# A tower kernel with one more half-split pair in layer 2, its row copies on ScalarE, and its last output in three parts

## The edit

Pair 7 of layer 2 goes from kind W to kind P and is mixed: its first tile stays whole, its second is split, with half a cast on ScalarE and half a subtraction on GpSimd. The tail is used in the order 5, 6, 7 in place of 7, 5, 6. The row list is copied by ScalarE, once the low part of pair 0 of layer 1 is there, and the gather that was issued a chunk earlier now follows pair 3 of layer 1; the last of the eight follows pair 1 of layer 2. At the end, the last ReLU of the second half is done in two parts; the first half of y is a weighted sum on VectorE and one product with a column of ones, and the second half is made in two parts of 256 columns.

```diff
@@ -53,8 +53,8 @@
 
 
 
-KIND = {1: "PDWPPDWP", 2: "DPDWPPDW"}
-MIXED = {1: [], 2: [5]}
+KIND = {1: "PDWPPDWP", 2: "DPDWPPDP"}
+MIXED = {1: [], 2: [5, 7]}
 ORDER = {n: {k: [g for g in range(PAIRS) if KIND[n][g] == k] for k in "WPD"} for n in (1, 2)}
 WHOLE_TILES = {n: [g * PAIR + t for g in range(PAIRS) for t in range(PAIR)
                    if KIND[n][g] == "W" or (g in MIXED[n] and t == 0)] for n in (1, 2)}
@@ -66,7 +66,7 @@
 
 MADE = {1: list(range(PAIRS)), 2: [g for g in range(PAIRS) if g not in TAIL]}
 USE = {1: [2, 0, 1, 6, 3, 4, 5, 7], 2: [0, 1, 2, 3, 4]}
-TAIL_USE = [7, 5, 6]
+TAIL_USE = [5, 6, 7]
 
 
 
...
@@ -304,7 +303,9 @@
 
         HID1_BANKS = [[0, 3, 5, 1], [6, 7, 4, 2]]
         HID2_BANKS = [[0, 3], [5, 1]]
-        Y_BANKS = [6, 7]
+
+        Y_PARTS = [(0, COLS, 6), (COLS, COLS // 2, 7), (COLS + COLS // 2, COLS // 2, 2)]
+        half_sum = whole[0][:, 0, :]
 
         first_ids_loaded = sem("first_ids_loaded")
         ids_loaded = sem("ids_loaded")
...
@@ -467,17 +470,12 @@
             tiles_free(CHUNKS - 1, 4)
             sp.dma_start(wt2_sb, wt2.rearrange("(t p) n -> p t n", p=128)).then_inc(wt2_loaded, 16)
 
-            sp.wait_ge(y_ready, 2)
+            sp.wait_ge(y_ready, len(Y_PARTS))
             sp.dma_start(out.rearrange("b one -> one b"), y_sb).then_inc(y_stored, 16)
             sp.wait_ge(y_stored, 16)
 
         @block.gpsimd
         def _(pool):
-            def stage_rows(c, s):
-
-                nc.gpsimd.tensor_copy(rows_now[s][:, :], rows_sb[:, bass.ds(c * PER_GROUP, PER_GROUP)]
-                                      ).then_inc(rows_staged, 1)
-
             def rows_there():
                 pool.wait_ge(rows_staged, 1)
                 pool.sem_inc(rows_staged, -1)
@@ -532,39 +530,29 @@
                     gather_two(6, 1)
                     take_low(2, c, s, 4)
                     gather_two(7, 1)
+                    return
+
+                second = isinstance(c, int) and c == 1
+                fed = 0 if second else 1
+                take_low(1, c, s, 0)
+                if second:
+                    pool.wait_ge(rows_ready, 5)
                     free_buffer(1, 0)
-                    stage_rows(3, 1)
-                    return
-
-                begun = 0 if isinstance(c, int) and c <= 2 else LEAD
-                begins = 0 if isinstance(c, int) and c <= 1 else LEAD
-                take_low(1, c, s, 0)
-                if isinstance(c, int) and c == 1:
-                    rows_there()
                 take_low(1, c, s, 3)
-                fed = 2 if begins else 0
-                gather_two(begun, fed - begun if begins else 0)
+                gather_two(0, fed)
                 take_low(1, c, s, 4)
                 take_low(1, c, s, 7)
                 take_low(2, c - 1, s - 1, 5)
+                take_low(2, c - 1, s - 1, 7)
                 gather_two(fed, 3)
                 if not is_last(c):
                     take_square_low(c + 1)
                 gather_two(fed + 3, 3)
-                if three_ahead and begins:
+                take_low(2, c, s, 1)
+                gather_two(fed + 6, 2 - fed)
+                take_low(2, c, s, 4)
+                if three_ahead:
                     free_buffer(b, next_turn)
-                    stage_rows(c + 3, b)
-                take_low(2, c, s, 1)
-                if three_ahead and begins:
-                    rows_there()
-                    for n in range(LEAD):
-                        gather(b, n, gather_done[b])
-                elif three_ahead:
-                    gather_two(6, 2)
-                take_low(2, c, s, 4)
-                if three_ahead and not begins:
-                    free_buffer(b, next_turn)
-                    stage_rows(c + 3, b)
                     rows_there()
 
             pool.wait_ge(rows_ready, 1)
@@ -573,11 +561,8 @@
             pool.wait_ge(rows_ready, 2)
             for n in range(PER_GROUP):
                 gather(1, n, gather_done[1])
-            pool.wait_ge(rows_ready, 3)
-            pool.wait_ge(first_spread, 2)
+            pool.wait_ge(rows_ready, 4)
             free_buffer(0, 0)
-            stage_rows(2, 0)
-            rows_there()
             for c in range(UNROLL):
                 chunk(c, c, c // 2, (c + 1) // 2)
             with pool.Fori(1, CHUNKS // UNROLL - 1) as i:
@@ -586,6 +571,7 @@
             for c in range(CHUNKS - UNROLL, CHUNKS):
                 chunk(c, c % UNROLL, c // 2, (c + 1) // 2)
             take_low(2, CHUNKS - 1, CHUNKS - 1, 5)
+            take_low(2, CHUNKS - 1, CHUNKS - 1, 7)
 
         @block.scalar
         def _(act):
...
@@ -740,6 +726,11 @@
                 take_high(2, c, s, 4)
                 if not last:
                     keep0(c + 1, b)
+                if not (isinstance(c, int) and c + 3 >= CHUNKS):
+
+                    act.wait_ge(low["P"], number(1, c, 0) + 1)
+                    nc.scalar.copy(rows_now[b][:, :], rows_sb[:, bass.ds((c + 3) * PER_GROUP, PER_GROUP)]
+                                   ).then_inc(rows_staged, 1)
 
             act.wait_ge(first_picked, FIRST_PICKED["x"])
             nc.scalar.copy(xall[0][:, :], xps).then_inc(xall_loaded[0], 16)
...
@@ -779,11 +770,13 @@
                 for m in range(BLOCKS2):
 
                     act.wait_ge(hid2_psum, n * BLOCKS2 + m + 1)
-                    relu(hid2[:, m, n * COLS:(n + 1) * COLS], banks[:, HID2_BANKS[n][m], :],
-                         bt2_sb[:, m:m + 1]).then_inc(hid2_ready, 1)
-            for n in range(2):
+                    cols = COLS // 2 if (n, m) == (1, BLOCKS2 - 1) else COLS
+                    for a in range(0, COLS, cols):
+                        relu(hid2[:, m, n * COLS + a:n * COLS + a + cols], banks[:, HID2_BANKS[n][m], a:a + cols],
+                             bt2_sb[:, m:m + 1]).then_inc(hid2_ready, 1)
+            for n, (a, cols, bank) in enumerate(Y_PARTS):
                 act.wait_ge(y_psum, n + 1)
-                nc.scalar.copy(y_sb[:, n * COLS:(n + 1) * COLS], banks[0:1, Y_BANKS[n], :]).then_inc(y_ready, 1)
+                nc.scalar.copy(y_sb[:, a:a + cols], banks[0:1, bank, 0:cols]).then_inc(y_ready, 1)
 
         @block.vector
         def _(dve):
@@ -886,6 +879,8 @@
                 if first:
                     layer1(c, s, turn, FIRST_MADE[1][:7])
                     take_low(1, c, s, 1)
+                    dve.wait_ge(gather_done[1], 16 * PER_GROUP)
+                    first_rows(3, 1)
                     layer1(c, s, turn, FIRST_MADE[1][7:])
                 else:
                     if isinstance(c, int) and c == 1:
@@ -945,6 +940,10 @@
                     own_group[:, :].unsqueeze(2).to_broadcast([128, GROUPS, n]),
                     ALU.bitwise_and).then_inc(first_spread, 1)
 
+            def first_rows(c, s):
+                nc.vector.tensor_scalar(rows_now[s][:, :], ids_sb[:, c * PER_GROUP:(c + 1) * PER_GROUP],
+                                        base_sb, None, ALU.add).then_inc(rows_ready, 1)
+
             def layer0_first(g):
                 for t in range(PAIR):
                     dve.wait_ge(first_picked, FIRST_PICKED[g, t])
...
@@ -984,6 +985,15 @@
                 for m in range(BLOCKS1):
                     hidden1_low(n, m)
 
+            dve.wait_ge(top_loaded, TOP_LOADS * 16)
+            dve.wait_ge(hid2_ready, 1)
+            nc.vector.tensor_scalar(whole[0][:, 1, :], hid2[:, 0, 0:COLS], wt3_sb[:, 0:1], None, ALU.mult
+                                    ).then_inc(half_summed, 1)
+            dve.wait_ge(hid2_ready, BLOCKS2)
+            dve.wait_ge(half_summed, 1)
+            nc.vector.scalar_tensor_tensor(half_sum, hid2[:, 1, 0:COLS], wt3_sb[:, 1:2], whole[0][:, 1, :],
+                                           ALU.mult, ALU.add).then_inc(half_summed, 1)
+
         @block.tensor
         def _(pe):
             def contract(layer, c, s, y, pairs, first=None, last=None):
@@ -1121,12 +1131,17 @@
                                                     start=k == 0 and j == 0,
                                                     stop=k == BLOCKS1 - 1 and j == PARTS - 1)
                     last.then_inc(hid2_psum, 1)
-            for n in range(2):
-                cols = slice(n * COLS, (n + 1) * COLS)
-                pe.wait_ge(hid2_ready, (n + 1) * BLOCKS2)
-                for k in range(BLOCKS2):
-                    last = nc.tensor.matmul(banks[0:1, Y_BANKS[n], :], wt3_sb[:, k:k + 1], hid2[:, k, cols],
-                                            start=k == 0, stop=k == BLOCKS2 - 1)
+            for n, (a, cols, bank) in enumerate(Y_PARTS):
+                y = banks[0:1, bank, 0:cols]
+                if n == 0:
+                    pe.wait_ge(ones_there, 1)
+                    pe.wait_ge(half_summed, 2)
+                    last = nc.tensor.matmul(y, ones[:, :], half_sum, start=True, stop=True)
+                else:
+                    pe.wait_ge(hid2_ready, 2 * BLOCKS2 + n - 1)
+                    for k in range(BLOCKS2):
```

(16 more changed lines are left out.)

## The computation

```python
e = jnp.stack([tbl_f[ids[:, f]] for f in range(32)], axis=1)      # 1024 x 32 x 16
x0 = h = e
for i in range(3):                                                # W_i: 128 maps
    z = (x0[:, :, None, :] * h[:, None, :, :]).reshape(B, F * G, E)
    y = relu(einsum('oc,bce->boe', W_i, z) + b_i)
    x_keep, h = (y[:, :64], y[:, 64:]) if i < 2 else (y, y)
    xs.append(x_keep)
z = sum(concatenate(xs, axis=1), axis=2)                          # 1024 x 256
h = maximum(concatenate([z, dense_ctx], 1) @ W_top1 + b_top1, 0)  # 512
h = maximum(h @ W_top2 + b_top2, 0)                               # 256
y = h @ W_top3                                                    # 1024 x 1
```

## Baseline

| what | before |
|---|---|
| median of 3 runs | 944.33 us (943.47 to 944.62) |
| profiled execution, its span | 944.44 us, 942.6 us |
| PE busy (TensorE matmul) | 927.8 us, 98% |
| DVE busy (VectorE) | 896.0 us, 95% |
| POOL busy (GpSimd) | 788.6 us, 84% |
| ACT busy (ScalarE) | 613.3 us, 65% |
| idle of POOL before L498 (plow), mostly for ACT phigh L636 | 52.5 us |
| idle of POOL before L486 (gathers), mostly "issue" | 65.3 us |
| mean of one full-precision matmul instruction (whole, w_whole) | 592 ns |

### Profiler output for the unedited kernel

The page is one execution under the profiler, slowest core; times in us unless marked ns, Lnnn a source line. Parts: engine busy times, 40 slices in busy tenths (PEclk is TensorE's granted clock), DMA queues, the critical chain, the costliest instruction groups (busy, mean ns, idle before and its releaser), DMA issues.

```text
span 942.6 us, 11995 instructions
## 1 busy us (share of the span) xinstructions
PE 927.8 (98%) x3224; PEld 605.8 (64%) x3224; DVE 896.0 (95%) x831; ACT 613.3 (65%) x742; POOL 788.6 (84%) x545
## 2 busy tenths in 40 slices
PE   7999999999999999999999999999999999999999
PEld 3566666666666666666666666666666666666665
DVE  3899999999999999999999999999999999999981
ACT  4666666666766666666666667666666666666754
POOL 6889989899988989898898999889899989886620
PEclk9999999999999999999999999999999999999999
DMA  6754354455445435544543554454355445435100
GB/s 213 300 197 178 129 197 143 155 192 198 146 159 197 150 145 191 197 148 157 195 146 151 192 197 145 160 197 147 148 191 197 145 160 196 154 144 190 35 23 0
DMA packets 43311, 153.25 MB, mean 163 GB/s; under 512 B 8631, under 2 KB 21815, under 8 KB 26904
## 3 DMA queue, kind: packets, MB, share of 16 engines
q1 hardware_dynamic: 33368, 148.05, 41.9%
q0 software_dynamic: 8192, 2.11, 2.3%
q10 hardware_dynamic: 1728, 2.81, 0.9%
HBM read 148.75 MB, written 4.20 MB: 162 GB/s over the span
## 4 chain that ended last, share of the span: by engine, by line
PE 80%; POOL 5%; issue 3%; DVE 2%; ACT 1%; DVEq 0%; POOLq 0%; ACTq 0%
PE banks L1013 68%; PE banks L1026 9%; POOL plow L498 3%; POOL gathered L486 2%; PE banks L1120 1%; PE banks L1040 1%; PE banks L1032 1%; DVE pfull L823 1%; DVE whole L823 0%; POOL zsq L505 0%; DVE dlow L832 0%; PE banks L1128 0%; PE banks L1042 0%; DVE banks L823 0%; ACT phigh L636 0%
## 5 line engine op out<-in xcount | busy, mean ns | idle before, releaser
L498 POOL TENSOR_TENSOR plow<-pfull,phigh 128x1024 fp32r<-128x1024 f32 (+1 forms) x224 | 497.3, 2240 | 52.5 <-ACT phigh L636 51.0
L636 ACT CAST phigh<-pfull 128x1024 fp32r<-128x1024 f32 (+1 forms) x224 | 221.4, 988 | 138.4 <-DVE pfull L823 136.6
L486 POOL DMA_INDIRECT gathered<-in_tables,rows_now x256 | 246.3, 962 | 65.3 <-issue 58.8
L823 DVE TENSOR_TENSOR pfull<-xsh,banks 128x1024 f32<-128x1024 f32 x224 | 271.3, 1211 | 3.0 <-ACT banks L613 3.0
L1013 PE MATMUL banks<-whole,w_whole 128*128 128x512 f32 x512 | 240.6, 592 | 0.6 <-DVE whole L823 0.5
L1013 PE MATMUL banks<-phigh,w_high 128*128 128x512 f32 x416 | 215.4, 518 | 4.5 <-POOL plow L498 4.5
L636 ACT CAST dhigh<-banks 128x1024 fp32r<-128x1024 f32 x160 | 162.5, 1016 | 87.6 <-DVE banks L823 82.3
L823 DVE TENSOR_TENSOR banks<-xsh,banks 128x1024 f32<-128x1024 f32 x160 | 196.0, 1225 | 5.2 <-ACT banks L613 3.4
L832 DVE TENSOR_TENSOR dlow<-banks,dhigh 128x1024 fp32r<-128x1024 f32 x160 | 194.5, 1216 | 1.1 <-ACT dhigh L636 1.1
L1013 PE MATMUL banks<-plow,w_high 128*128 128x512 f32 x416 | 164.1, 395 | 0.0
L1013 PE MATMUL banks<-phigh,w_low 128*128 128x512 f32 x416 | 164.0, 394 | 0.0
(11 more groups left out here) (67 smaller groups left out, 681.6 us busy)
## 6 DMA issues: line engine op xcount, KB each, us to landing
xsh<-x_scratch SPq DMA_DIRECT2D x128, 1024.0 KB, 6.0
xall<-x_scratch SPq DMA_DIRECT2D x31, 256.0 KB, 3.0
gathered<-in_tables,rows_now POOLq DMA_INDIRECT x256, 5.2
x_scratch<-gathered SPq DMA_DIRECT2D x32, 128.0 KB, 1.8
xsh<-in_wt SPq DMA_DIRECT2D x2, 512.0 KB, 3.9
pfull<-in_w_split ACTq DMA_DIRECT2D x1, 768.0 KB, 4.4
pfull<-in_w_split ACTq DMA_DIRECT2D x1, 704.0 KB, 5.8
w_whole<-in_w_whole ACTq DMA_DIRECT2D x1, 320.0 KB, 6.3
```

The lines of the kernel that those rows point to most:

```text
L486: pool.indirect_dma_start(out=gathered[s][:, n * EMBED:(n + 1) * EMBED], out_offset=None, in_=tables, in_offset=bass.IndirectOffsetOnAxis( ...
L498: nc.gpsimd.tensor_tensor(plow[k][:, t, :], pfull[:, k, t, :], phigh[k][:, t, :], ALU.subtract).then_inc(low["P"], 1)
L636: nc.scalar.copy((phigh if kind == "P" else dhigh)[k][:, t, :], full).then_inc(high[kind], 1)
L823: nc.vector.tensor_tensor(dst, xsh[s % 2][:, g * PAIR:(g + 1) * PAIR, :], twice(h1 if layer == 1 else h2), ALU.mult).then_inc(made[kind], 1)
```

## A guess before measuring

TensorE bounds the kernel before, GpSimd at 27.6 us per chunk after. Chunks +4.8 us, slack -0.7, first and last chunks -0.5, end -1.3: together about +2.3, forecast 946.6 us, range 940.0 to 950.5.

## Timing with the edit

Change in run time: +1.2%.

The changed kernel takes 955.18 us, median of 4 runs (954.64 to 956.24), against 944.39 us: a ratio of 1.0121, 95% interval 1.0105 to 1.0136. It is slower, as forecast, but by 10.8 us and not by 2.3, and outside the range. The profiled execution has a span of 953.4 us, before 942.6.

The account below looks back on a forecast made before the run.

Parts of the forecast that it names:

- GpSimd comes to 27.6 us per chunk, more than TensorE's 27.27: GpSimd's steady chunk: 26.55 us of own work, plus 1.25 for the subtraction, less 0.2 for the moved row copy.
- GpSimd becomes the limit, so a chunk grows by 0.17 us: Steady chunks: GpSimd bounds, TensorE and VectorE wait for low parts; about 28 chunks with gathers at +0.17 us, +4.8 us.
- A whole tile costs TensorE 0.86 us, a split one 0.69: TensorE's matmuls: one tile per chunk becomes split, so TensorE's own chunk falls by 0.17 us to about 27.27.
- The half subtraction costs GpSimd: GpSimd in each chunk: the new split tile adds one subtraction of 512 columns, 1.25 us.
- ScalarE takes the extra cast and copy without delay: ScalarE, busy 65% of the span, was to absorb the added cast and row copy without delay.
- The shorter end saves 1.3 us: After the last ReLU: fewer and narrower full-precision instructions, 3.59 to about 2.5 us, and a shorter copy, -1.3 us.
- About 0.5 us saved in the first and last chunks, 0.7 us of slack used up once, nothing from the other parts: First chunk and last two, without gathers two ahead, save 0.5 us; some 0.7 us of slack is taken off once.
- The strongest way to the other side: GpSimd's steps pack closer, TensorE stays the limit and gains 0.17 us in 32 chunks: about 938 us; chance of faster 0.24.

## Afterwards

### Why the prediction had the direction and missed the size

The main cause of the 10.8 us is that the half subtraction of pair 7 on GpSimd lengthened a path that closes on itself over two chunks and runs through GpSimd, TensorE, ScalarE and VectorE. With pair 7 whole again and the rest of the change kept the kernel took 939.2 us, so that one step costs 16.0 us, and the rest of the change gives back 4.8. With all steps kept and one gather moved off that path, and not one instruction less, the kernel took 944.3 us.

The path, in the changed kernel: GpSimd makes the low part of pair 3 of layer 1 at 502.22 us and ends that of pair 1 of layer 2 at 524.06; TensorE waited for it and works to the end of layer 1 of the next chunk at 542.1; ScalarE's ReLU and VectorE's products up to pair 3 of layer 1 follow, then the cast of that pair, and GpSimd is back at the same step at 558.06. That is 55.84 us for two chunks, 27.92 each, where a chunk of the kernel before took 27.48.

- "GpSimd comes to 27.6 us per chunk, more than TensorE's 27.27": right in size. The trace after shows chunks of 27.66 us in which GpSimd never waits for long, and with the one gather moved the steady chunks are 27.54 to 27.61.
- "GpSimd becomes the limit, so a chunk grows by 0.17 us" (27.60 - 27.44 is 0.16): this is the step that failed. It took the largest sum of one engine as the length of a chunk. Each engine here waits for the others in a fixed order, and the longest circuit of such waits bounds as well. GpSimd's part of it, from pair 3 of layer 1 to the end of pair 1 of layer 2, was 20.63 us before (523.69 to 544.32) and is 21.84 after. In the kernel before the same circuit had little slack, which shows where TensorE takes up pair 1:

```profile
541.94 2.38 POOL L498 TENSOR_TENSOR plow<-pfull,phigh 128x1024 fp32r<-128x1024 f32 x1
```

```profile
544.65 0.40 PE L1013 MATMUL banks<-phigh,w_high 128*128 128x512 f32 x1
```

GpSimd ended at 544.32 and TensorE, without a gap, came to it at 544.65: 0.33 us of slack in two chunks of 27.44. Of the 1.21 us that the circuit grew, 0.88 were left over it, 0.44 per chunk. The other stretches were as long as after: from TensorE's start on pair 1 to the ReLU 562.66 - 544.65 = 18.01 us, after 542.14 - 524.12 = 18.02; from the ReLU to GpSimd's pair 3 of layer 1 578.57 - 562.66 = 15.91, after 558.06 - 542.14 = 15.92. Measured, the chunk grew by 0.46 us, 12.5 over 27 chunks, where 4.8 over 28 were forecast. That the circuit runs through TensorE, ScalarE and VectorE is read from the timelines; no run changed their part of it. The experiments show GpSimd's part.
- What shows that it is the place and not the amount of work: without a gather that stands behind pair 1 of layer 2, GpSimd had 1.25 us per chunk less to do and the kernel took 954.1 us; without a gather that stands ahead of it, 936.8 us. The Trainium skill, Perfetto Trace Analysis, Identifying the Most-Contended Engine, says to take the engine with the highest occupancy as the one to optimize first. In the changed kernel, from 130 to 820 us, VectorE was busy 677.2 of 690 us and GpSimd 636.1 (TensorE's matmuls 680.4, its weight loads 449.5), so it would point away from the engine where one gather per chunk was worth 18.4 us. For this kernel the measurement decides. The Trainium skill, Perfetto Trace Analysis, Optimization Strategy, advises to find what the gaps of the engine wait for and to make those dependencies start sooner. That is what the moved gather did for TensorE's wait on pair 1, and the measurement agrees: 10.9 us.
- "A whole tile costs TensorE 0.86 us, a split one 0.69": the 27.27 us per chunk that follow fit the kernel with one gather per chunk left out ahead of pair 1, where TensorE is busy almost without a gap in chunks of 27.32 us; VectorE is as full there, so the run shows that TensorE needs no more than that. In the changed kernel nothing of the 0.17 us could be had, as its chunks of 27.94 us were longer than TensorE's work. The half subtraction costs GpSimd 7.35 - 6.01 = 1.3 us, forecast 1.25. The Trainium skill, GPSIMD Engine Reference, Performance versus the Vector engine, has VectorE roughly twice as fast at two-input elementwise work. The trace agrees, with 2.40 us on GpSimd and 1.13 us from start to start on VectorE for 1,024 columns.
- "ScalarE takes the extra cast and copy without delay": nothing in the rows is against it. The cast on the circuit starts at 556.85, and VectorE's product ended at 555.52 + 1.22 = 556.74.
- "The shorter end saves 1.3 us": it saved 1.0. From the first product of y to the end of the span are 4.8 us for 5.9; the products took 2.75 us and not 2.5. They were also not all behind the last ReLU in the kernel before: the first began at 936.74, and that ReLU ran from 936.84 to 937.53.
- "About 0.5 us saved in the first and last chunks, 0.7 us of slack used up once, nothing from the other parts": mis-sized. By the squares' low parts on GpSimd, one per chunk, the changed kernel is 0.7 us earlier at the first, loses 1.1 from the first to the third and 12.5 in the 27 chunks that follow, and gains 2.1 after the last, the end among them: together the 10.8. With pair 7 whole again and all else kept the kernel took 939.2 us, 4.8 below before. The spans differ by 5.5: 0.6 us before the first of these low parts, 2.4 between the first and the third, 1.5 in the 27 chunks that follow and 1.1 after the last. Which part of the change saves the 2.4 and the 1.5 (the row copies on ScalarE, or the gather that no longer runs a chunk ahead) wasn't tried. The kind of pair 7 cost 3.5 us between the first and the third of them, which the forecast didn't have either, and why is open.

The strongest way to the other side, GpSimd's steps packing closer so that the kernel gains, didn't come about: a whole pair took GpSimd 2.40 us before and after.

### What to carry to other kernels

Where several engines are nearly full and feed each other, don't stop at the largest sum of one engine: follow one late result round through the others until it meets itself, divide by the number of chunks that it took, and add the new work only to the circuits that it lies on. The slack of such a circuit (here 0.33 us in two chunks) says how much of the new work is free. A steady time that alternates (27.6, 28.2 us here) is a hint at a circuit over two chunks: it went with this one in the two kernels at 27.94 us and was gone from the steady chunks of the two in which GpSimd's part of it was shorter by one gather. Work of an engine that nobody waits for soon, such as a gather two chunks ahead, belongs behind the results that another engine is waiting for; moving one was worth 10.9 us.

### What was not expected of the hardware

Nothing of the chip itself: the granted clock was full, and matmuls, subtractions and gathers took what they had taken before (a gather 0.95 us for 0.96, with 0.30 us of issue between two). What was unexpected was how exactly the engines' order sets the time: a circuit read off one trace as 27.92 us per chunk stood at 27.94 with 38 us of work taken off the engine that seemed full.
